# Expert tiles of a mixture-of-experts kernel: inner rows turned through DRAM and a VectorE block transpose

## The chip, the cores and the metric

One core of a Trainium2 chip runs the whole program as one launch. The metric is device time in microseconds of one execution. The kernel before has a median of 982.86 us in three runs (980.08 to 984.79); the execution that was profiled took 985.68 us.

## What is computed

2048 tokens of 512 numbers pass a retention-like cross-attention and then a feed-forward layer with 16 routed experts (four per token) and one shared pair, each in fp32. The change concerns the second part alone. Cut to what matters:

```python
def ffn(x, Wg, W1, W3, W2, Ws1, Ws3, Ws2):          # DIM 512, INTER 352, 16 experts, 4 per token
    scores = softmax(xt @ Wg.T)                      # two best groups of four, then four best experts
    h = silu(einsum('td,eid->eti', xt, W1)) * einsum('td,eid->eti', xt, W3)
    expert_out = einsum('eti,edi->etd', h, W2)
    y = einsum('etd,te->td', expert_out, combine)    # combine: the four weights of a token
    z = silu(xt @ Ws1.T) * (xt @ Ws3.T) @ Ws2.T      # shared, INTER 704
    return y + z
x = x + attention(layernorm(x), ctx)
x = x + ffn(layernorm(x))
```

## The kernel before

**Stages.** Attention fills the first 240 us. Then come three phases of one form: 16 tiles of 128 tokens for the first half of the shared pair (base 0 in the code, up to about 354 us), 80 tile slots for the routed experts (base NT, up to about 860 us), and 16 tiles for the second half of the shared pair (base NT + NR). Routing scatters the token rows, sorted by expert, into `xslot_d` in DRAM, and each expert's rows are filled up to whole tiles. Slots that no expert needs stand at the ends of the order; of slot 79, which is never needed, the up product runs and the down product does not. In the last phase GpSimd gathers each token's four rows from `yslot_d` and VectorE adds them with their weights.

**One tile.** Products in fp32 are made of three: each factor is split into a high part, rounded to the matmul's format, and a low part (high x high, high x low, low x high). SyncE loads the tile's 128 x 512 rows in four DMAs (`load_tile`, L394). VectorE turns 32 x 32 blocks into a PSUM bank (`x_turn`, L1403); the DMAs have put the blocks where this makes a full transpose. ScalarE writes the high part (`x_high`, L802), VectorE the low part (`x_low`, L1410). The *up product* (`up`, L1079 to L1081) is 24 matmuls, 12 into bank 2 and 12 into bank 3 (128 x 352 each). ScalarE takes silu of bank 2 (`silu_g`, L795), VectorE multiplies it with bank 3 to `hx`, the tile's inner rows (`h_mult`, L1394). TensorE turns `hx` with three transposes into bank 4 (`tr_h`, L1137, whose matmuls are at L885). ScalarE writes `hhi` (`h_high`, L838), VectorE `hlo` (`h_low`, L1416). The *down product* (`down`, L1131 to L1133) is nine matmuls of 128 x 512; ScalarE evacuates (`y_evac`, L845) and SyncE stores the rows (`store_y`, L418).

**Order.** `stream` (L94) writes each engine's order down by hand: one list of steps for each phase, and for each step how many tiles ahead of step s it runs; the middle of a phase is a loop of four tiles a pass (two on ScalarE). On TensorE step s is `down(s-1)`, `tr_h(s)`, `up(s+1)`. On SyncE it is the four x loads of tile s+4 and the y store of tile s-1. Each engine runs its list strictly in order and waits on semaphores (`h_ready`: hx written; `h_tr`: turned; `h_hi`, `h_lo`: split; `mm1`, `mm2`: up and down product done; `y_out`: evacuated). `hx`, `hhi` and `hlo` exist once, so a tile's transposes wait for `h_lo` of the tile before.

**Weights.** There are 18 sets (two shared, 16 experts) in two slots of `whi` and `wlo`. GpSimd's `split` (L526) makes high and low parts from `raw`, which also has two slots: it waits for the last up product of the set that used the slot (`mm1`), casts and subtracts W1 and W3 (L533, L535), waits for that set's last down product (`mm2`), casts and subtracts W2 (L537, L539), and then `next_raw` issues the DMA for the set two further on (L544, 2176 KB). In the program's DMA queues, GpSimd's transfers are q0, and SyncE's are q1.

Of the kernel before, what the change touches and what calls it, by code (L numbers as in the profile page):

```python
# [93 lines left out]
def stream(eng, phases, aheads, ring, ramp=2):  # L94

    most, least = max(aheads), min(aheads)
    starts = [sum(ph[0] for ph in phases[:i]) for i in range(len(phases) + 1)]

    def peeled(s):
        for i, ahead in enumerate(aheads):  # L100
            for p, (tiles, looped, fns, each_pass) in enumerate(phases):
                t = s + ahead - starts[p]
                if 0 <= t < tiles and fns[i]:
                    fns[i](t, t % ring, t // ring)

    at = -max(0, most)
    for p, (tiles, looped, fns, each_pass) in enumerate(phases):
# [6 lines left out]
        if hi > lo:  # L114
            with eng.Fori(0, (hi - lo) // ring) as j:
                if each_pass:
                    each_pass(j)
                for u in range(ring):
                    for i, ahead in enumerate(aheads):
                        t = lo - starts[p] + u + ahead  # L120
                        if fns[i]:
                            fns[i](ring * j + t, t % ring, j + t // ring)
            at = hi
# [5 lines left out]
def xattn_moe(nc, x, heads, wg, wo, gn, wr, wexp, tables, qdecay, out):  # L129
    outer = ExitStack()  # L130
    with outer:
# [110 lines left out]
        hhi = sb3("hhi", [P, IC * P], F32R)  # L242
        hlo = sb3("hlo", [P, IC * P], F32R)
# [10 lines left out]
        scat = sb3("scat", [P, XR, D], F32)  # L254

# [9 lines left out]
        yslot_d = nc.dram_tensor("yslot_d", [NR * P, D], F32, kind="Internal").ap()  # L265

# [38 lines left out]
        silu, h_ready, h_tr, h_hi, h_lo, h_pad = (sem(n) for n in ("silu", "h_ready", "h_tr", "h_hi", "h_lo", "h_pad"))  # L305
        mm2 = sem("mm2")
# [29 lines left out]
        def _(sp):  # L336
# [97 lines left out]
            def load_slots(t, r, turn):  # L434
# [7 lines left out]
                load_tile(NT, xslot_d)(t, r, turn)  # L442

            sp.wait_ge(y_zeroed, 16 * (NR - NT * TOPK) // 8)
            stream(sp, [(NR, True, (load_slots, store_y, None), None),
                        (NT, False, (load_tile(NT + NR, xn_d), None, store_out), None)], (XG, -1, -3), XG)
# [5 lines left out]
        def _(pool):  # L452
# [122 lines left out]
            for r in range(XR):  # L575
                pool.wait_ge(xn_stored[r], 16 * (NT // XR))
            pool.wait_ge(first_lo, NT)
# [54 lines left out]
        def _(act):  # L632
# [158 lines left out]
            def silu_g(base):  # L791
                def fn(t, p, half):
                    act.wait_ge(mm1, 2 + base + t + 1)
# [40 lines left out]
            def h_high(base):  # L834
                def fn(t, p, half):
                    act.wait_ge(h_tr, base + t + 1)
                    act.wait_ge(mm2, base + t)
                    act.activation(hhi[:, :], ps[:, 4, 0:IC * P], ACT.Copy).then_inc(h_hi, 1)  # L838
                return fn

            def y_evac(t, p, half):
                act.wait_ge(mm2, NT + t + 1)
                if type(t) is not int or t >= 2:
                    act.wait_ge(y_stored[p], 16 * half)
# [17 lines left out]
            def exponents(t, p, half):  # L862
                if type(t) is int and t == 5:
# [4 lines left out]
            pipeline(act, NT, [(1, x_high_on), (0, silu_on), (0, h_high(0)), (0, second_high), (0, exponents)], ramp=12)  # L868
            stream(act, [(NR, True, (x_high(NT), silu_g(NT), y_evac, h_high(NT)), None),
                         (NT, True, (x_high(NT + NR), silu_g(NT + NR), None, h_high(NT + NR)), None)], (1, 0, -1, 0), 2)  # L870
# [3 lines left out]
        def _(pe):  # L874
# [184 lines left out]
            def up(base, which, halves=(0, 1)):  # L1059
                def fn(t, r, turn):  # L1060
                    p = r % 2
                    a, need = which(t, 2 + r)
                    pe.wait_ge(x_lo, base + t + 1)
                    if 1 in halves:
# [7 lines left out]
                    for m in halves:  # L1072
                        if base == 0 and type(t) is int and t == 0:
# [42 lines left out]
            def down(base, which):  # L1116
                def fn(t, r, turn):
# [3 lines left out]
                    if base == NT and type(t) is int and t == NR - 1:  # L1121
                        pe.wait_ge(y_out, base + t + 1)
# [4 lines left out]
                    for k in range(IC):  # L1127
                        c = W13 + k * D
                        hh, hl = hhi[:, k * P:(k + 1) * P], hlo[:, k * P:(k + 1) * P]
# [7 lines left out]
            def tr_h(base):  # L1137
                def fn(t, p, half):
# [4 lines left out]
                    transposes(ps[:, 4, :], hx[:, :], IC, h_tr)  # L1143
# [20 lines left out]
            def up_on(t, r, turn):  # L1164
# [3 lines left out]
                elif type(t) is not int or t:  # L1168
                    up(0, first)(t, r, turn)

            up(0, first, (0,))(1, 1, 0)
            pipeline(pe, NT, [(-1, down(0, first)), (0, tr_h(0)), (1, up_on)], ring=XG, ramp=3)
            pe.wait_ge(rt_done, 1)
            stream(pe, [(NR, True, (down(NT, routed), tr_h(NT), up(NT, routed)), load_words),
                        (NT, True, (down(NT + NR, last), tr_h(NT + NR), up(NT + NR, last)), None)], (-1, 0, 1), XG)


        @block.vector
        def _(dve):
# [233 lines left out]
            def h_low(base):  # L1413
                def fn(t, p, half):
                    dve.wait_ge(h_hi, base + t + 1)
                    dve.tensor_tensor(hlo[:, :], ps[:, 4, 0:IC * P], hhi[:, :].bitcast(F32), ALU.subtract).then_inc(h_lo, 1)  # L1416
                return fn

# [143 lines left out]
            def x_low_r(t, r, turn):  # L1562
                if type(t) is not int or t >= 1:
                    x_low(NT)(t, r, turn)

            def expert_rows(t, r, turn):
                if type(t) is int and t == NT - 1:
                    x_turn(NT)(0, 0, 0)
                    x_low(NT)(0, 0, 0)
                    x_turn(NT)(1, 1, 0)  # L1570
# [54 lines left out]
            issued = {"comb": 0, "y_out": 2 + NT + NR}  # L1625

            def add_last(t, r, turn):
                p = r % 2
                dve.wait_ge(mm2, NT + NR + t + 1)
                if issued["comb"]:  # L1630
                    dve.wait_ge(comb, issued["comb"])
                dve.tensor_tensor(x1[:, t:t + 1, :], x1[:, t:t + 1, :], ps[:, 5 + p:6 + p, :], ALU.add).then_inc(y_out, 1)  # L1632
                issued["y_out"] += 1
# [89 lines left out]
```

## Time and profile before

| | before |
|---|---|
| median of 3 runs | 982.86 us (980.08 to 984.79) |
| the profiled execution, its own time | 985.68 us |
| its span | 984.1 us |
| granted TensorE clock, mean | 0.988 |
| TensorE busy (matmuls) | 942.4 us, 96% |
| VectorE busy | 517.8 us, 53% |
| GpSimd busy | 485.6 us, 49% |
| ScalarE busy | 332.9 us, 34% |
| DMA queue q1 (SyncE), share of 16 engines | 33.9% |
| DMA queue q0 (GpSimd), share of 16 engines | 23.5% |

The span is the profiled part of one execution; its own time is 1.6 us longer. Busy shares are means over stages with different limits. Instructions that issue DMAs, waits and register operations count as no engine's busy time, so the page has no such share for SyncE; its queue is read from its timeline. In the rows, `SPq` and `POOLq` are the instruction queues of SyncE and GpSimd, and `[1.51 <-DVE hx]` behind a row is the idle time before it and what ended that.

### The profile page before, as it was taken

The page shows a single profiled execution, that of the slowest core. Times are in us where ns is not written, and L with a number is a line of the kernel's source. Part 1 is how long each engine was busy: PE and PEld are TensorE (multiplying, and loading weights), DVE is VectorE, ACT ScalarE, POOL GpSimd, SP SyncE. Part 2 cuts the span into 40 slices and gives each one's busy share as a digit, 9 for nine tenths or more (in the row PEclk, how much of TensorE's full clock was granted, in tenths as well). Part 3 has the DMA queues.
Part 4 walks back from the last instruction along what each step waited for, and adds up shares of the span by engine and source line. Part 5 has one row for each costly group of instructions (what it writes and reads, how often), then busy time and mean ns, then how long its engine had stood idle before and what let it go on. Part 6 is the DMA issues. An engine that isn't in the chain of part 4 may idle for free. (4 is left out here: it accounts for less than half of the span.)

```text
span 984.1 us, 19017 instructions
## 1 busy us (share of the span) xinstructions
PE 942.4 (96%) x5226; PEld 837.7 (85%) x5227; DVE 517.8 (53%) x1026; ACT 332.9 (34%) x711; POOL 485.6 (49%) x345
## 2 busy tenths in 40 slices
PE   8999997999899989999999999999999999996998
PEld 5777885788789978999999999999999999986887
DVE  6656667988875533333333333333333333365796
ACT  4465553454143213332223332333333223321121
POOL 1146667771366681435455553355555532345660
PEclk9999999999999999999999999999999999997999
DMA  6749995573767747245525555545555322586872
GB/s 217 252 140 407 390 343 205 194 210 109 241 225 256 244 170 270 72 169 176 176 85 176 176 176 173 173 159 172 169 172 174 102 85 85 149 215 192 232 218 83
DMA packets 120646, 187.85 MB, mean 191 GB/s; under 512 B 13600, under 2 KB 71072, under 8 KB 117920
## 3 DMA queue, kind: packets, MB, share of 16 engines
q1 hardware_dynamic: 106704, 107.96, 33.9%
q0 software_dynamic: 13904, 79.44, 23.5%
q8 instruction: 18, 0.29, 0.1%
q14 instruction: 20, 0.16, 0.1%
HBM read 111.85 MB, written 75.50 MB: 190 GB/s over the span
## 5 line engine op out<-in xcount | busy, mean ns | idle before, releaser
L1079 PE MATMUL ps<-whi,xhi 128*128 (+1 forms) x896 | 301.3, 336 | 1.8 <-issue 1.2
L1081 PE MATMUL ps<-whi,xlo 128*128 (+1 forms) x896 | 291.5, 325 | 0.0
L1080 PE MATMUL ps<-wlo,xhi 128*128 (+1 forms) x896 | 291.1, 325 | 0.0
L1079 PEld LDWEIGHTS ps<-whi,xhi 128*128 128x128 f32 x896 | 170.9, 191 | 2.9 <-issue 1.9
L1080 PEld LDWEIGHTS ps<-wlo,xhi 128*128 128x128 f32 x896 | 171.5, 191 | 0.0
L1081 PEld LDWEIGHTS ps<-whi,xlo 128*128 128x128 f32 x896 | 170.4, 190 | 0.0
L795 ACT ACTIVATE sg<-ps 128x352 f32<-128x352 f32 x112 | 52.1, 465 | 319.8 <-PE ps L1081 284.9
L1394 DVE TENSOR_TENSOR hx<-ps,sg 128x352 f32<-128x352 f32 x112 | 58.7, 524 | 192.7 <-ACT sg L795 172.7
L1416 DVE TENSOR_TENSOR hlo<-ps,hhi 128x384 fp32r<-128x384 f32 x112 | 62.3, 557 | 168.2 <-ACT hhi L838 166.7
L533 POOL CAST whi<-raw 128x2816 fp32r<-128x2816 f32 x16 | 40.6, 2536 | 216.1 <-PE ps L1081 216.1
L1131 PE MATMUL ps<-whi,hhi 128*128 (+1 forms) x333 | 132.5, 398 | 3.3 <-DVE hlo L1416 2.0
L1133 PE MATMUL ps<-whi,hlo 128*128 (+1 forms) x333 | 131.9, 396 | 0.0
L1132 PE MATMUL ps<-wlo,hhi 128*128 (+1 forms) x333 | 131.1, 394 | 0.0
L626 POOL DMA_INDIRECT raw<-yslot_d,sloti x64 | 66.5, 1038 | 77.6 <-DMA yslot_d<-ysb 29.2
L535 POOL TENSOR_TENSOR wlo<-raw,whi 128x2816 fp32r<-128x2816 f32 x16 | 100.4, 6278 | 2.4 <-POOL whi L533 0.2
L845 ACT ACTIVATE ysb<-ps 128x512 f32<-128x512 f32 x80 | 47.9, 599 | 130.6 <-PE ps L1133 128.8
L592 POOL DMA_INDIRECT xslot_d<-scat,sloti x64 | 63.3, 990 | 49.6 <-issue 17.2
L1403 DVE STREAM_TRANSPOSE ps<-xg 128x512 f32<-128x512 f32 x112 | 80.5, 719 | 6.8 <-DMA xg<-xslot_d 6.8
L1131 PEld LDWEIGHTS ps<-whi,hhi 128*128 128x128 f32 x333 | 62.9, 189 | 16.0 <-issue 3.1
L838 ACT ACTIVATE hhi<-ps 128x384 fp32r<-128x384 f32 x112 | 54.6, 487 | 64.2 <-PE ps L885 53.1
L1410 DVE TENSOR_TENSOR xlo<-ps,xhi 128x512 fp32r<-128x512 f32 x112 | 75.1, 671 | 1.8 <-ACT xhi L802 1.8
L1133 PEld LDWEIGHTS ps<-whi,hlo 128*128 128x128 f32 x333 | 62.5, 188 | 14.4
(189 smaller groups left out, 1412.3 us busy)
## 6 DMA issues: line engine op xcount, KB each, us to landing
raw<-wexp_in POOLq DMA_DIRECT2D x18, 2176.0 KB, 9.2
xslot_d<-zero SPq DMA_DIRECT2D x10, 2048.0 KB, 21.8
xg<-xslot_d SPq DMA_DIRECT2D x320, 64.0 KB
yslot_d<-ysb SPq DMA_DIRECT2D x80, 256.0 KB
xg<-xn_d SPq DMA_DIRECT2D x128, 64.0 KB
xq<-x_in SPq DMA_DIRECT2D x16, 256.0 KB, 3.2
gate_d<-gate_out SPq DMA_DIRECT2D x16, 256.0 KB, 2.4
yslot_d<-zero SPq DMA_DIRECT2D x2, 2048.0 KB, 18.9
```

Of the source, the lines that this page charges most:

```text
L535: pool.tensor_tensor(wlo[:, p, up], raw[:, p, up], whi[:, p, up].bitcast(F32), ALU.subtract).then_inc(w13_ready, 1)
L592: pool.indirect_dma_start(out=xslot_d, out_offset=bass.IndirectOffsetOnAxis(ap=sloti[:, t * TOPK + k:t * TOPK + k + 1], axis=0), in_=scat[ ...
L626: pool.indirect_dma_start(out=gath[:, t % GR, k, :], out_offset=None, in_=yslot_d, in_offset=bass.IndirectOffsetOnAxis(ap=sloti[:, t * TOP ...
L1079: pe.matmul(ps[:, 2 + m, 0:INTER], xh, wh, start=(k == 0), stop=False)
L1080: pe.matmul(ps[:, 2 + m, 0:INTER], xh, wl, start=False, stop=False)
L1081: mm = pe.matmul(ps[:, 2 + m, 0:INTER], xl, wh, start=False, stop=(k == KT - 1))
L1131: pe.matmul(ps[:, 5 + p, :], hh, wh, start=(k == 0), stop=False)
L1132: pe.matmul(ps[:, 5 + p, :], hh, wl, start=False, stop=False)
L1133: mm = pe.matmul(ps[:, 5 + p, :], hl, wh, start=False, stop=(k == IC - 1))
L1403: dve.transpose(ps[:, p, :], xg[:, r, :].rearrange("p (c k j) -> p k c j", c=NQ, k=KT)).then_inc(x_tr, 1)
L1410: dve.tensor_tensor(xlo[:, p, :], ps[:, p, :], xhi[:, p, :].bitcast(F32), ALU.subtract).then_inc(x_lo, 1)
L1416: dve.tensor_tensor(hlo[:, :], ps[:, 4, 0:IC * P], hhi[:, :].bitcast(F32), ALU.subtract).then_inc(h_lo, 1)
```

## The change

For the 80 expert slots the three TensorE transposes go. VectorE writes the inner rows to `hrow` (two buffers) as rows. SyncE stores them to `h_d` in DRAM (`store_h`, one DMA of 128 x 384, 192 KB), a ring of four tiles, and loads them back in four DMAs (`load_h`, 32 x 4 pieces of 96 numbers each) to `hblk`, also a ring of four, in the block order that one VectorE block transpose of 128 x 384 (`h_turn`) makes into a full transpose. The columns come out in another order than from TensorE; the host permutes the rows of the experts' W2 to fit. `hhi` and `hlo` get two buffers each. Shared tiles of both phases keep the TensorE transposes.

The orders change with it; `stream` now takes each phase's own steps. In the expert phase, step s is on TensorE `down(s-2)`, `up(s+2)`, so that between a tile's up product and its down product stand three other up products and three other down products; on VectorE `h_row(s)`, `h_turn(s-2)`, `x_turn(s+2)`, `h_low(s-2)`, `x_low(s+2)`; on ScalarE `silu(s)`, `h_high(s-2)`, `x_high(s+2)`, `y_evac(s-3)`; on SyncE `store_h(s)`, the x loads of s+6, `store_y(s-3)`, `load_h(s)`. In the second shared phase it is `tr_h(s)`, `down(s-1)`, `up(s+2)`. Slot 79 is now left out on every engine.

```diff
+        hrow = sb3("hrow", [P, 2, IC * P], F32)
+        hblk = sb3("hblk", [P, XG, IC * P], F32)
...
+        h_d = nc.dram_tensor("h_d", [XG * P, IC * P], F32, kind="Internal").ap()
...
+            def store_h(t, r, turn):
...
+                hold(sp, h_ready, NT + t + 1)
+                if type(t) is not int or t >= XG:
+                    hold(sp, h_loaded[r], 16 * NQ * turn)
+                sp.dma_start(h_d[r * P:(r + 1) * P, :], hrow[:, r % 2, :]).then_inc(h_stored[r], 16)
+
+            def load_h(t, r, turn):
...
+                hold(sp, h_stored[r], 16 * (turn + 1))
+                if type(t) is not int or t >= XG:
+                    hold(sp, h_tr, NT + t - XG + 1)
+                blocks = h_d[r * P:(r + 1) * P, :].rearrange("(c i) (q n) -> i q c n", i=Q, q=NQ)
+                for q in range(NQ):
+                    sp.dma_start(hblk[q * Q:(q + 1) * Q, r, :].rearrange("i (c n) -> i c n", c=NQ),
+                                 blocks[:, q, :, :]).then_inc(h_loaded[r], 16)
...
-            stream(sp, [(NR, True, (load_slots, store_y, None), None),
-                        (NT, False, (load_tile(NT + NR, xn_d), None, store_out), None)], (XG, -1, -3), XG)
+            stream(sp, [(NR, True, [(0, store_h), (XG + 2, load_slots), (-3, store_y), (0, load_h)], None),
+                        (NT, False, [(0, None), (XG + 2, load_tile(NT + NR, xn_d)), (-4, store_out), (0, None)], None)], XG)
...
-            stream(act, [(NR, True, (x_high(NT), silu_g(NT), y_evac, h_high(NT)), None),
-                         (NT, True, (x_high(NT + NR), silu_g(NT + NR), None, h_high(NT + NR)), None)], (1, 0, -1, 0), 2)
+            stream(act, [(NR, True, [(0, silu_g(NT)), (-2, h_high(NT)), (2, x_high_e), (-3, y_evac)], None),
+                         (NT, True, [(0, silu_g(NT + NR)), (-1, h_high(NT + NR)), (2, x_high(NT + NR)), (0, None)], None)], 2)
...
                     if base == NT and type(t) is int and t == NR - 1:
+                        pe.wait_ge(mm1, 2 + base + t)
                         pe.sem_inc(mm1, 1)
                         return
...
-            stream(pe, [(NR, True, (down(NT, routed), tr_h(NT), up(NT, routed)), load_words),
-                        (NT, True, (down(NT + NR, last), tr_h(NT + NR), up(NT + NR, last)), None)], (-1, 0, 1), XG)
+            stream(pe, [(NR, True, [(0, None), (-2, down(NT, routed)), (2, up_e)], load_words),
+                        (NT, True, [(0, tr_h(NT + NR)), (-1, down(NT + NR, last)), (2, up(NT + NR, last))], None)], XG)
...
+            def h_row(base):
...
+                    dve.wait_ge(silu, base + t + 1)
...
+                            dve.wait_ge(h_stored[(r + 2) % XG], 16 * (turn + r // 2))
...
+                    dve.tensor_tensor(hrow[:, r % 2, 0:INTER], ps[:, 3, 0:INTER], sg[:, :], ALU.mult).then_inc(h_ready, 1)
...
+            def h_turn(t, r, turn):
...
+                dve.wait_ge(h_loaded[r], 16 * NQ * (turn + 1))
+                dve.wait_ge(h_lo, NT + t)
+                dve.transpose(ps[:, 4, 0:IC * P], hblk[:, r, :].rearrange("p (c k j) -> p k c j", c=NQ, k=IC)).then_inc(h_tr, 1)
...
+            stream(dve, [(NR, True, [(0, h_row(NT)), (-2, h_turn), (0, None), (2, x_turn_r), (-2, h_low(NT)), (0, None), (2, x_low_r),
+                                     (0, None), (0, None), (0, None)], None),
...
+        if turned:
+            down = down.reshape(NQ, IC, Q, D).transpose(1, 0, 2, 3).reshape(IC * P, D)
```

The change moves instructions at two places of which the prediction speaks. The first is SyncE, in the loop over expert tiles, here one tile of four (ISA and REGISTER_ALU rows set registers; `xg` are the x tiles). Before:

```order
L394 ISA [waits x_tr]
L394 DMA xg<-xslot_d 32x4x128
L394 ISA
L394 DMA xg<-xslot_d 32x4x128
L394 ISA
L394 DMA xg<-xslot_d 32x4x128
L394 ISA
L394 DMA xg<-xslot_d 32x4x128
L417 REGISTER_ALU
L418 ISA [waits y_out]
L418 DMA yslot_d<-ysb 128x512
```

Of the change, the same place, in two pieces. First the inner rows' store and the x loads:

```order
L336 ISA [waits h_ready,c_loaded]
L459 DMA h_d<-hrow 128x384 [waits h_loaded2,c_loaded]
L400 REGISTER_ALU
L403 ISA [waits x_tr]
L403 DMA xg<-xslot_d 32x4x128
L403 ISA
L403 DMA xg<-xslot_d 32x4x128
L403 ISA
L403 DMA xg<-xslot_d 32x4x128
L403 ISA
L403 DMA xg<-xslot_d 32x4x128
L426 REGISTER_ALU
```

Then, right behind, the y store and the load back:

```order
L427 ISA [waits y_out]
L427 DMA yslot_d<-ysb 128x512
L336 ISA
L336 ISA [waits h_stored2,c_loaded]
L469 DMA hblk<-h_d 32x4x96 [waits h_tr,c_loaded]
L469 DMA hblk<-h_d 32x4x96 x3
L336 ISA
L459 DMA h_d<-hrow 128x384 [waits h_ready,c_loaded,h_loaded3]
```

A tile had five DMAs and now has ten; the load back waits for the store at the head of its own step, and the next tile's store stands behind it.

The second place is TensorE, in its loop over expert tiles, between the end of one tile's down product and the start of an up product (`const` is the identity that turns a block). Before:

```order
L1132 REGISTER_ALU
L1132 MATMUL ps<-wlo,hhi 128x512
L1133 MATMUL ps<-whi,hlo 128x512
L885 MATMUL ps<-const,hx 128x128 [waits h_lo,h_ready]
L885 MATMUL ps<-const,hx 128x128 x2
L1063 REGISTER_ALU
L1071 REGISTER_ALU [waits h_ready,x_lo]
L1079 ISA [waits w13_ready]
L1079 MATMUL ps<-whi,xhi 128x352
L1080 REGISTER_ALU
```

Of the change, the same place:

```order
L1189 REGISTER_ALU
L1189 MATMUL ps<-wlo,hhi 128x512
L1190 MATMUL ps<-whi,hlo 128x512
L1117 REGISTER_ALU
L1119 REGISTER_ALU [waits x_lo]
L1126 REGISTER_ALU [waits h_ready]
L1136 ISA [waits w13_ready]
L1136 MATMUL ps<-whi,xhi 128x352
L1137 REGISTER_ALU
L1137 MATMUL ps<-wlo,xhi 128x352
```

The three transposes and the wait for `h_lo` at them are gone from between the two products; the up product that follows is that of the tile four behind the down product's in the order, where before it was two.

## Rows read from the trace of the kernel before

**Rows 1.** Window: length, busy of PE, PEld, DVE, ACT, POOL, PEclk, DMA share, GB/s; groups.
```profile
420.00:820.00 400.00, 400.00 (x2295) 370.22 (x2294) 146.49 (x256) 123.85 (x256) 201.61 (x70) 1.00 0.46 156
...
L885 PE MATMUL ps<-const,hx 128*128 128x128 f32 x192 | 31.3, 271 | 0.0
...
L544 POOL DMA_DIRECT2D raw<-wexp_in x13 | 7.4, 568 | 9.6 <-POOL wlo L539 9.6
```

**Rows 2.** Timeline of PE, one tile's transposes: start, duration, instruction.
```profile
602.40 0.39 PE L1131 MATMUL ps<-whi,hhi 128*128 x1
...
604.49 0.49 PE L885 MATMUL ps<-const,hx 128*128 128x128 f32 x3
604.74 0.41 PE L1079 MATMUL ps<-whi,xhi 128*128 x1
604.98 0.32 PE L1080 MATMUL ps<-wlo,xhi 128*128 x1
605.14 0.32 PE L1081 MATMUL ps<-whi,xlo 128*128 x1
```

**Rows 3.** Timeline of SP's queue, 599 to 635 us; one x load's issue, 420:800.
```profile
599.94 2.27 SPq L394 DMA_DIRECT2D xg<-xslot_d  x4
...
618.13 0.37 SPq L418 DMA_DIRECT2D yslot_d<-ysb  x1
619.05 1.83 SPq L394 DMA_DIRECT2D xg<-xslot_d  x4
624.47 0.37 SPq L418 DMA_DIRECT2D yslot_d<-ysb  x1
625.12 2.60 SPq L394 DMA_DIRECT2D xg<-xslot_d  x4
...
631.30 3.05 SPq L394 DMA_DIRECT2D xg<-xslot_d  x4
...
L394 SPq DMA_DIRECT2D xg<-xslot_d x240: 316/317/1494, 423.9 to 795.9; - x120
```

**Rows 4.** Timelines of ACT and DVE, one tile's h chain.
```profile
605.18 0.48 ACT L838 ACTIVATE hhi<-ps 128x384 fp32r<-128x384 f32 x1
...
603.10 0.53 DVE L1394 TENSOR_TENSOR hx<-ps,sg 128x352 f32<-128x352 f32 x1 [1.81 <-ACT sg L795]
605.70 0.56 DVE L1416 TENSOR_TENSOR hlo<-ps,hhi 128x384 fp32r<-128x384 f32 x1 [2.08 <-ACT hhi L838]
```

**Rows 5.** The page's DMA issues: KB each, median us from issue to landing.
```profile
xq<-x_in SPq DMA_DIRECT2D x16, 256.0 KB, 3.2
gate_d<-gate_out SPq DMA_DIRECT2D x16, 256.0 KB, 2.4
```

**Rows 6.** Timeline of POOL, one weight set; landing of all weight loads at L544.
```profile
608.97 2.54 POOL L533 CAST whi<-raw 128x2816 fp32r<-128x2816 f32 x1 [16.09 <-PE ps L1081]
...
617.88 1.46 POOL L537 CAST whi<-raw 128x1536 fp32r<-128x1536 f32 x1
...
623.74 0.57 POOL L544 DMA_DIRECT2D raw<-wexp_in  x1 [0.75 <-POOL wlo L539]
...
DMA to landing us min/median/max: 8.5/9.5/15.5
```

**Rows 7.** DMA queues (packets, MB, share), 374:385, then 386:390.
```profile
q0 software_dynamic: 250, 4.07, 93.3%
q1 hardware_dynamic: 229, 0.11, 3.9%
...
q1 hardware_dynamic: 1496, 1.06, 85.9%
```

**Rows 8.** Timeline of POOL, the first two weight loads of experts.
```profile
372.35 0.61 POOL L607 DMA_DIRECT2D raw<-wexp_in  x1
373.01 0.58 POOL L544 DMA_DIRECT2D raw<-wexp_in  x1
```

**Rows 9.** Timeline of DVE behind them.
```profile
388.73 0.73 DVE L1403 STREAM_TRANSPOSE ps<-xg 128x512 f32<-128x512 f32 x1 [4.29 <-DMA xg<-xslot_d]
```

More of the change, by code:

```diff
@@ L99, in peeled @@
     def peeled(s):
-        for i, ahead in enumerate(aheads):
-            for p, (tiles, looped, fns, each_pass) in enumerate(phases):
+        for i in range(len(phases[0][2])):
+            for p, (tiles, looped, parts, each_pass) in enumerate(phases):
+                ahead, fn = parts[i]
                 t = s + ahead - starts[p]
-                if 0 <= t < tiles and fns[i]:
-                    fns[i](t, t % ring, t // ring)
+                if 0 <= t < tiles and fn:
+                    fn(t, t % ring, t // ring)
     at = -max(0, most)
-    for p, (tiles, looped, fns, each_pass) in enumerate(phases):
+    for p, (tiles, looped, parts, each_pass) in enumerate(phases):
         lo = starts[p] + min(max(0, ramp - least), tiles)
@@ L305, in xattn_moe @@
         silu, h_ready, h_tr, h_hi, h_lo, h_pad = (sem(n) for n in ("silu", "h_ready", "h_tr", "h_hi", "h_lo", "h_pad"))
+        h_stored = [sem(f"h_stored{r}") for r in range(XG)]
+        h_loaded = [sem(f"h_loaded{r}") for r in range(XG)]
         mm2 = sem("mm2")
@@ L792, in fn @@
                 def fn(t, p, half):
+                    if base == NT and type(t) is int and t == NR - 1:
+                        act.wait_ge(silu, base + t)
+                        act.sem_inc(silu, 1)
+                        return
                     act.wait_ge(mm1, 2 + base + t + 1)
@@ L842, in y_evac @@
                 act.wait_ge(mm2, NT + t + 1)
+                if type(t) is int and t == NR - 1:
+                    act.wait_ge(y_out, 2 + NT + t)
+                    act.sem_inc(y_out, 1)
+                    return
                 if type(t) is not int or t >= 2:
@@ L1061, in fn @@
                     p = r % 2
-                    a, need = which(t, 2 + r)
+                    a, need = which(t, XG + (r + 2) % XG)
+                    two = base == NT and type(t) is int and t in (2, 3)
                     pe.wait_ge(x_lo, base + t + 1)
-                    if 1 in halves:
+                    if 1 in halves and not two:
                         pe.wait_ge(h_ready, base + t)
@@ L1072, in fn @@
                     for m in halves:
+                        if two and m:
+                            pe.wait_ge(h_ready, base + t)
                         if base == 0 and type(t) is int and t == 0:
@@ L1142, in fn @@
                     pe.wait_ge(h_lo, base + t)
[L1143 removed]
+                    transposes(ps[:, 4, :], hrow[:, p % 2, :] if base else hx[:, :], IC, h_tr)
                 return fn
```

108 lines of the change are left out of this document (80 added, 28 removed).

## The prediction

> **What bounds the kernel now.** I read the page's busy times first, then single stages, then each engine in the stage that is longest. By the page (the table above) TensorE is busy for 96% of the span; between 420 and 820 us, inside the expert tiles, for all of it, at a granted clock of 1.00 [rows 1]. So there the tile period is TensorE's own time: 64 tiles (192 transposes, three to a tile) and 13 weight loads in 400 us [rows 1], 6.25 us a tile and 4.92 tiles or 30.77 us per weight load. The timeline splits the period: down products start at 602.40, the three transposes at 604.49, the next up product at 604.74 [rows 2]. The transposes take 0.25 us, and the first up matmul 0.24 instead of the 0.16 of the next (604.98 to 605.14): 0.33 us per tile.
>
> SyncE's queue issues per tile a y store and four x loads. The store's step takes 0.65 us (624.47 to 625.12); four loads span 1.83 us with a last issue of 0.317, so one every 0.505 and 2.02 for four; a loop pass adds 0.27 once in four tiles (618.13 to 619.05 instead of 0.65) [rows 3]. That is 2.74 of 6.25 us; it has room.
>
> **The change, part by part.** *Removed on TensorE.* Three transposes in 80 expert tiles: 80 x 0.33 = 26.4 us. Slot 79 is also skipped: its up product, 24 matmuls at 0.16 [rows 2], is 3.84 us. All of it is on the path before. The period that TensorE alone asks for falls to 5.92 us.
>
> *Added on VectorE and ScalarE.* h_turn is a block transpose of 128x384; the 128x512 one takes 0.73 us [rows 9], so three quarters, 0.55. VectorE is busy 146.5 of 400 us [rows 1], 2.3 us a tile; 2.9 of 5.92 costs nothing by itself. The rest only changes places. If VectorE's order held it up, the wait would show at up products, since x_turn stands behind h_turn; that is the price of a late h below.
>
> *The way through DRAM.* h_row ends 0.53 us after a start that is 0.7 behind the down product's first matmul (603.10 against 602.40) [rows 2, 4], so 1.23 behind the up product. Its down product comes after three other up products and three other down products, 3 x 5.92 = 17.8 us behind the up product. Turning and splitting take 0.55 + 0.48 + 0.56 = 1.6 [rows 4]; this leaves 15.0 us for store and load. Such transfers land 2.4 us (a store of 256 KB) and 3.2 us (a load of 256 KB) behind their issue [rows 5]. With no other traffic this is covered, three times over. What is not covered is the queue.
>
> *SyncE's queue.* store_h is one more DMA (0.65 us, as the y store), load_h four of 32 x 4 pieces (2.02, as x loads of the same 32 x 4 pieces). Per tile: 0.65 + 2.02 + 0.65 + 2.02 + 0.07 = 5.41 of 5.92 us. What issuing the shorter pieces costs no row shows: between half of an x group (4.4 in all) and the 2.27 of the group at 599.94 [rows 3] (5.7). I take 5.41, the row of the same piece count. Beside the issue stands the transfer, for which I go by the 3.2 us of a 256 KB load [rows 5]. The Trainium skill (DMA: Bandwidth & Descriptors, "Specifications") gives 512 B as the least transfer for line rate, with a read-modify-write below it; h pieces are 96 numbers, 384 B, and no row of this kernel shows such packets. As an estimate by that page, an h load at half rate would land 3.2 us later, and where it stands with a weight load, once each, the sum below would be up to 13 x 3.2 = 42 us higher.
>
> *What is queued behind load_h.* The queue is in order, and load_h(s) waits for h_stored(s), 3.3 us behind the issue of store_h(s). Undisturbed (2.4) there is no wait. But a weight load takes 8.5 / 9.5 / 15.5 us from issue to landing [rows 6], longer than a tile. While two of them ran, the small transfers got 229 packets beside the 250 large ones in 11 us, and 1496 in the 4 us from 386 us on, with the weights landed [rows 7]. An h store is 128 packets, and in front of it in the same queue stand up to 512 of an x group: a store issued into a weight load lands when that has landed, plus (512 + 128) / 1496 x 4 = 1.7 us: 11.2 us behind the weight load's issue. Meanwhile x loads, y stores and later h stores stand behind the waiting load_h. The x groups themselves also issue more slowly then, 2.60 and 3.05 us against 1.83 [rows 3]: up to 2.0 us per weight load, 0.44 in the mildest case (599.94). I take 1.2, half way.
>
> With u the time from the weight load's issue to the store's, load_h is due at u + 3.3 + 1.0 and waits 6.9 - u. Since a weight load is longer than a period, one store always falls into it, u from 0 to 5.92: a wait between 6.9 and 1.0 us. What sets u: the weights' second half is split after the last down product of the set before in that slot, and this now ends 3 x 3.84 + 4 x 2.08 = 19.8 us behind its up product, so the casts at L537 move from 8.9 us behind L533 (617.88 against 608.97) [rows 6] to about 20, and the weight load's issue goes from 14.8 to about 26. In periods of 5.92 this puts one store 1 us ahead of the issue and the next at u = 4.9. A slip of 1 us turns 2 of waiting into 6.9, so I don't trust the phase and take the mean, 3.9, with both ends for the range. The move of the split alone is hidden: a set's down products come four tiles later.
>
> *Sum for SyncE, per weight load:* 4.92 x 5.41 = 26.6, + 1.2 + 3.9 = 31.7 us. TensorE would ask for 30.77 - 4.92 x 0.33 = 29.1. So the queue becomes the bound, 0.9 us above the 30.77 of before: 13 x 0.9 = **+11.7 us**, in place of 13 x 1.6 saved.
>
> *The start.* Two weight loads are issued at 372.35 and 373.01 [rows 8]; already before, an x load held VectorE 4.29 us after them [rows 9]. A store issued then lands after both, some 9.5 us later than above. That is most of the 15 us of room; store, load and the wait for the queue need the rest. Between 0 (the room just does) and +10 (all of it shows), taken the middle, **+5**.
>
> *The end.* The last y stores come up to two up products (7.7 us) later in TensorE's order, and the gather of the combine waits for them. Its combines are spread over the second shared phase, 16 tiles long, so I take 0, bounds 0 and +7.7.
>
> *Sum.* 985.7 (own time of the profiled execution) + 11.7 + 5 - 5.3 (the 16 other expert tiles x 0.33) - 3.8 = 993.3. The median of the runs shown is 0.29% below the profiled one, so 990; I take **989 us**, since the kind phase pulls to that side.
>
> **Rivals.** *A, TensorE stays the bound.* For it: 100% busy, and the queue's plain sum is below the period. It holds if the wait is under 1.3 us per weight load (29.1 - 26.6 - 1.2), that is if a store gets through a weight load or the phase is the kind one. Then 985.7 - 26.4 - 3.8 = 955.5, **953** at the median. Against it: 229 packets in 11 us. The Trainium skill (DMA: Bandwidth & Descriptors, "Issuing engines are not separate DMA queues") says that the time a sequencer needs to initiate a DMA is usually small relative to the DMA itself. By that rule this rival would be the forecast; rows 3 speak against it, with 1.83 us for issuing 256 KB.
>
> *B, the queue is bound harder.* If SyncE's lateness keeps stores at the early part of the weight loads, the wait is nearer 5.5 than 3.9 and the start costs 10: 985.7 + 13 x (33.3 - 30.8) + 10 - 9.1 = 1019, **1016**. It decides from 5 us of wait per weight load. h pieces that move slowly would act the same way.
>
> *C, the removed time was not there.* If the transposes overlap what comes before and after, only slot 79 goes: 982.9 - 3.8 = **979**. Against it: the starts in rows 2.
>
> **How the numbers follow.** Forecast (queue-bound, wait 2.2 to 5.0 us) 0.48, its own range 968 to 1004; A 0.32; B 0.14; C 0.06. A measurement of this kernel tells about 0.5% from no change, 978 to 988. Faster: A 0.32, the forecast's low part 0.05, half of C 0.03: 0.40. Same: 0.15 + 0.03 = 0.18. Slower: 0.28 + 0.14 = 0.42. The range takes in A with what may be saved beside it (950) and half of B (1010).
>
> **What would show it.** Right: TensorE below 100% between 420 and 820 us, with gaps once per weight load in front of down products (for hlo) or up products (for xlo); SyncE waiting at load_h for DMA hrow to h_d some 4 us once per weight load; four x issues of 2 us or more in those tiles; L537 some 20 us behind L533. Wrong: TensorE still 100% busy with a period of 5.92 us (A), or 6.25 (C); waits at load_h in tiles without a weight load, or h loads that land much later than 3.2 us (B).

## The result and the profile after

The changed kernel takes 1027.01 us (median of 10 runs, 1024.33 to 1032.4) against 983.79 us of the kernel before (10 runs): a ratio of 1.0451, 95% interval 1.0421 to 1.0482. It is slower by 43 us. 989 us were predicted, with a range up to 1010. The profiled execution took 1028.3 us, its span is 1026.8. All ratios here are of fast runs alone, so one of turn_three_behind's four runs, 1.8% above its fastest, is in that kernel's median and not in its ratio.

The windows view of the kernel after, in the stretch of rows 1 (us, then busy time of each engine with its instructions, granted clock, DMA share, GB/s):

```profile
core 0: us, PE busy (x) PEld busy (x) DVE busy (x) ACT busy (x) POOL busy (x), PEclk, DMA share, GB/s
420.00:820.00 400.00, 367.32 (x1948) 335.51 (x1947) 170.64 (x295) 119.91 (x236) 189.97 (x66) 0.97 0.67 207
```

TensorE, which was busy for all of the 400 us [rows 1], now is for 367, its clock is 0.97 in place of 1.00, and its transposes are gone: it waits. The timeline of TensorE in the kernel after (start, duration, instruction, idle time before it and what ended that), four places: the first expert's down product, two neighbours in a quiet stretch, and the first matmuls of two down products 62 tiles apart:

```profile
388.37 0.78 PE L1188 MATMUL ps<-whi,hhi 128*128 x1 [11.99 <-DVE hlo L1485]
...
420.04 0.39 PE L1188 MATMUL ps<-whi,hhi_odd 128*128 x1
...
650.80 0.39 PE L1188 MATMUL ps<-whi,hhi_odd 128*128 x1
...
656.73 0.39 PE L1188 MATMUL ps<-whi,hhi 128*128 x1
...
838.48 0.39 PE L1188 MATMUL ps<-whi,hhi_odd 128*128 x1
```

Between 650.80 and 656.73 lie 5.93 us: in a tile without disturbance the period is what was worked out for TensorE alone, 5.92. Between 420.04 and 838.48 lie 62 tiles in 418.4 us, 6.75 us each. What is lost lies between the quiet tiles. The timeline of SyncE's queue, kernel after, shows where; a weight load is issued at 621.19:

```profile
621.17 0.37 SPq L427 DMA_DIRECT2D yslot_d<-ysb  x1
621.84 2.33 SPq L469 DMA_DIRECT2D hblk<-h_d  x4
624.96 0.34 SPq L459 DMA_DIRECT2D h_d<-hrow  x1
625.58 3.04 SPq L403 DMA_DIRECT2D xg<-xslot_d  x4
628.88 1.05 SPq L427 DMA_DIRECT2D yslot_d<-ysb  x1
634.43 1.74 SPq L469 DMA_DIRECT2D hblk<-h_d  x4
636.51 0.34 SPq L459 DMA_DIRECT2D h_d<-hrow  x1
637.12 1.85 SPq L403 DMA_DIRECT2D xg<-xslot_d  x4
639.18 0.37 SPq L427 DMA_DIRECT2D yslot_d<-ysb  x1
639.89 1.75 SPq L469 DMA_DIRECT2D hblk<-h_d  x4
642.03 0.34 SPq L459 DMA_DIRECT2D h_d<-hrow  x1
...
647.70 0.34 SPq L459 DMA_DIRECT2D h_d<-hrow  x1
...
653.60 0.34 SPq L459 DMA_DIRECT2D h_d<-hrow  x1
...
659.22 0.34 SPq L459 DMA_DIRECT2D h_d<-hrow  x1
```

SyncE issues load_h (L469) from 621.84 on, just behind the weight load, then the store of the next tile (624.96), x loads that take 3.04 us in place of 1.85, a y store of 1.05 us. Then it stands still until 634.43: load_h waits for the store. The waits view of SyncE's queue, 420 to 840 us (us in total, times, longest):

```profile
SPq L338 <- DMA h_d<-hrow: 53.6, 13, 6.2
```

One wait per weight load, 13 of them, 4.1 us each. Beside it the view has one wait of 0.4 us and none for VectorE's h rows: in this stretch SyncE is held up by its own issues and by the store it waits for, and by next to nothing else. VectorE, same stretch, kernel after:

```profile
625.62 0.53 DVE L1508 TENSOR_TENSOR hrow<-ps,sg 128x352 f32<-128x352 f32 x1 [2.83 <-ACT sg L830]
634.01 0.59 DVE L1516 STREAM_TRANSPOSE ps<-hblk 128x384 f32<-128x384 f32 x1 [7.87 <-DMA hblk<-h_d]
634.52 0.68 DVE L1469 STREAM_TRANSPOSE ps<-xg 128x512 f32<-128x512 f32 x1
```

The h load that was issued with the weight load lands near 634, some 12 us later. VectorE stands at h_turn for 7.87 us, with x_turn (634.52) behind it, and TensorE in turn gets its next down product late:

```profile
636.23 0.79 PE L1188 MATMUL ps<-whi,hhi_odd 128*128 x1 [5.30 <-DVE hlo_odd L1485]
```

From 636.51 on no wait of SyncE is shown. Its steps begin, by their stores, at 636.51, 642.03, ..., 659.22: 22.7 us for four tiles, **5.68 us a tile**. The next weight load is issued at 659.07, as the view of GpSimd shows (the second row is the cast of the second half of the weights, idle before it while it waits for the last down product of the set before):

```profile
621.19 0.57 POOL L572 DMA_DIRECT2D raw<-wexp_in  x1 [0.74 <-POOL wlo L567]
...
653.18 1.48 POOL L565 CAST whi<-raw 128x1536 fp32r<-128x1536 f32 x1 [19.17 <-PE ps L1190]
...
659.07 0.57 POOL L572 DMA_DIRECT2D raw<-wexp_in  x1 [0.75 <-POOL wlo L567]
```

In the four tiles between, SyncE has made up 4 x (5.92 - 5.68) = 1 us of what it lost.

### The profile page after: what moved, and what is told of

Read it like the earlier page. It is cut to its first block, busy times and chain, and to the rows that moved or that the text cites. A ratio compares the mean times of both kernels' runs of the same rounds, so it can differ in the third digit from the quotient of the medians.

```text
span 1026.8 us, 19649 instructions
## 1 busy us (share of the span) xinstructions
PE 935.1 (91%) x4962; PEld 824.9 (80%) x4963; DVE 562.3 (55%) x1103; ACT 339.6 (33%) x708; POOL 489.3 (48%) x346
## 4 chain that ended last, share of the span: by engine, by line
PE 36%; SPq 22%; issue 13%; DMA 13%; DVE 10%; ACT 3%; POOL 2%; ACTq 0%; DVEq 0%; POOLq 0%
SPq L469 9%; SPq L403 8%; DMA h_d<-hrow 7%; PE ps L1136 6%; PE ps L1137 6%; PE ps L1138 6%; DMA hblk<-h_d 5%; PE ps L1188 4%; PE ps L1190 3%; PE ps L1189 3%; SPq L427 2%; SPq L459 1%; SPq L336 1%; PE ps L991 1%; PE ps L1004 1%
## 5 line engine op out<-in xcount | busy, mean ns | idle before, releaser
L1136 PE MATMUL ps<-whi,xhi 128*128 (+1 forms) x888 | 294.6, 332 | 21.1 <-issue 20.5
L1508 DVE TENSOR_TENSOR hrow<-ps,sg 128x352 f32<-128x352 f32 x95 | 49.8, 524 | 214.4 <-ACT sg L830 203.2
L565 POOL CAST whi<-raw 128x1536 fp32r<-128x1536 f32 x16 | 23.5, 1469 | 185.5 <-PE ps L1190 185.5
L1188 PE MATMUL ps<-whi,hhi_odd 128*128 (+1 forms) x165 | 70.1, 425 | 35.0 <-DVE hlo_odd L1485 34.9
L1516 DVE STREAM_TRANSPOSE ps<-hblk 128x384 f32<-128x384 f32 x79 | 46.4, 587 | 94.9 <-DMA hblk<-h_d 94.9
L837 ACT ACTIVATE xhi<-ps 128x512 fp32r<-128x512 f32 x112 | 66.9, 598 | 50.5 <-DVE ps L1469 32.1
L1188 PE MATMUL ps<-whi,hhi 128*128 (+1 forms) x168 | 69.6, 414 | 14.5 <-DVE hlo L1485 12.8
L876 ACT ACTIVATE hhi_odd<-ps 128x384 fp32r<-128x384 f32 x55 | 27.0, 491 | 133.2 <-DVE ps L1516 116.2
L1190 PE MATMUL ps<-whi,hlo_odd 128*128 (+1 forms) x165 | 68.6, 416 | 0.5 <-issue 0.5
L1189 PE MATMUL ps<-wlo,hhi 128*128 (+1 forms) x168 | 67.1, 399 | 1.8 <-issue 1.8
```

The lines of the kernel that those rows point to most:

```text
L1136: pe.matmul(ps[:, 2 + m, 0:INTER], xh, wh, start=(k == 0), stop=False)
L1188: pe.matmul(ps[:, 5 + p, :], hh, wh, start=(k == 0), stop=False)
L1189: pe.matmul(ps[:, 5 + p, :], hh, wl, start=False, stop=False)
L1190: mm = pe.matmul(ps[:, 5 + p, :], hl, wh, start=False, stop=(k == IC - 1))
```

## The experiments

The theories, as the expectations number them: 1, a weight load holds back the h load, and h_turn has too little room for that; 2, SyncE's throughput is the bound, the sum of its issues and its wait for the h store; 3, the 384-byte pieces are slow; 4 (formed after the first four runs), every ring on the way has too little room. All kernels are timed against the kernel before on the same chip; ratios are to that, with 95% intervals.

**no_weight_loads.** Of each weight load issued at L572, 64 of 4352 columns are loaded.

```diff
-                pool.dma_start(raw[:, p, :], wexp[bass.ds(o + 2, 1), :, :].rearrange("a p n -> p (a n)")).then_inc(raw_loaded[p], 16)
+                pool.dma_start(raw[:, p, 0:64], wexp[bass.ds(o + 2, 1), :, 0:64].rearrange("a p n -> p (a n)")).then_inc(raw_loaded[p], 16)
```

> The changed kernel with the 14 weight loads issued at L572 cut to 64 of 4352 columns (the products then use old weights; nothing else is left out). Theory 1 (a weight load holds the packets of an h load back, h_turn stands two steps behind h_row and in front of the next x_turn, so TensorE stalls some 3.6 us per weight load, 13 x 3.6 = 47): the 13 stalls go, part of the stall at the start too, the end stays as long as it is: 965 to 985 us. Theory 2 (SyncE's sum of issues and its wait for the h store bound it): the wait goes, the issues (5.4 to 5.55 us a tile) stay under TensorE's 5.92: the same 965 to 985. Theory 3 (the 384-byte pieces of the h loads are slow by themselves, weight load or not): gaps remain in most tiles, over 1000 us.

975.67 us, ratio 0.9912 (0.9878 to 0.9946). The windows view of this kernel, same columns as above:

```profile
420.00:820.00 400.00, 399.68 (x2207) 369.04 (x2206) 190.44 (x335) 136.76 (x268) 205.43 (x71) 1.00 0.53 155
```

TensorE is the bound again, at full clock, with all ten DMAs a tile and their 384-byte pieces in place. So neither the pieces (theory 3) nor the issues are too much alone; it takes the weight load. Theories 1 and 2 both stand.

**weight_loads_in_8.** The same bytes in eight DMAs of columns each, the two weight loads at the start too.

```diff
+PARTS = 8
...
-                pool.dma_start(raw[:, p, :], wexp[bass.ds(o + 2, 1), :, :].rearrange("a p n -> p (a n)")).then_inc(raw_loaded[p], 16)
+                for c in range(0, WCOL, WCOL // PARTS):
+                    pool.dma_start(raw[:, p, c:c + WCOL // PARTS], wexp[bass.ds(o + 2, 1), :, c:c + WCOL // PARTS].rearrange("a p n -> p (a n)")).then_inc(raw_loaded[p], 16)
...
```

> The changed kernel with each expert weight load issued as 8 DMAs of 544 columns (2176 bytes a piece instead of 17408), the same bytes. Theory 1: what holds the h packets is that one of them goes for one large packet; with pieces an eighth as long the h load lands some us later at most, the stalls of 3.6 us per weight load fall under 1.5: 985 to 1005 us. If the weight load holds the others by its bytes and not by its packets: 1020 to 1035. Theory 2: SyncE still waits for the h store, but the store lands earlier too, 990 to 1010; its x issues stay slow. Theory 3: no change, 1020 to 1035.

1012.22 us, ratio 1.0267 (1.0221 to 1.0312): 15 us off by the medians (18 by the ratios), where 22 to 42 were expected by theory 1; theory 2's 990 to 1010 was just missed too. SyncE's wait for the store (same view as above) is 49.1 us in 19 pieces, the longest 5.6, in place of 53.6. Splitting the weight load helps a little, and the larger part stays.

**turn_three_behind.** h_turn, h_high, h_low and the down product a step later, the y store too; the ends of the phase are adapted.

```diff
-            stream(sp, [(NR, True, [(0, store_h), (XG + 2, load_slots), (-3, store_y), (0, load_h)], None),
+            stream(sp, [(NR, True, [(0, store_h), (XG + 2, load_slots), (-4, store_y), (0, load_h)], None),
...
-            stream(act, [(NR, True, [(0, silu_g(NT)), (-2, h_high(NT)), (2, x_high_e), (-3, y_evac)], None),
+            stream(act, [(NR, True, [(-4, y_late), (0, silu_g(NT)), (-3, h_high(NT)), (2, x_high_e), (-4, y_early)], None),
...
-            stream(pe, [(NR, True, [(0, None), (-2, down(NT, routed)), (2, up_e)], load_words),
+            stream(pe, [(NR, True, [(-3, down(NT, routed)), (0, None), (2, up_e)], load_words),
...
-            stream(dve, [(NR, True, [(0, h_row(NT)), (-2, h_turn), (0, None), (2, x_turn_r), (-2, h_low(NT)), (0, None), (2, x_low_r),
+            stream(dve, [(NR, True, [(0, h_row(NT)), (-3, h_turn), (0, None), (2, x_turn_r), (-3, h_low(NT)), (0, None), (2, x_low_r),
...
```

> The changed kernel with h_turn, h_high, h_low, the down product three steps behind instead of two (y_evac and store_y four); SyncE's list is otherwise the same. Theory 1: an h load has 5.9 us more until VectorE wants it, the stalls of 3.6 us per weight load go or fall under 0.5, the start's by half; the y stores come a step later (up to 6 us at the end): 975 to 995 us. Theory 2 (SyncE's throughput): its issues and its wait for the store are what they were: 1020 to 1035. Theory 3: as theory 2.

1026.09 us, ratio 1.0387 (1.0296 to 1.0478): no change that can be told from the noise. Theory 1 falls: it expected 975 to 995 from 5.9 us more for the h load. The wait has moved from h_turn to h_row, as the waits view of this kernel shows (420 to 820 us):

```profile
DVE hrow L1517 <- DMA h_d<-hrow: 61.8, 11, 8.6
```

**h_load_in_rows.** The four h loads read whole rows, a quarter of the packets; the inner columns then stand in a wrong order.

```diff
-                blocks = h_d[r * P:(r + 1) * P, :].rearrange("(c i) (q n) -> i q c n", i=Q, q=NQ)
                 for q in range(NQ):
-                    sp.dma_start(hblk[q * Q:(q + 1) * Q, r, :].rearrange("i (c n) -> i c n", c=NQ),
-                                 blocks[:, q, :, :]).then_inc(h_loaded[r], 16)
+                    sp.dma_start(hblk[q * Q:(q + 1) * Q, r, :], h_d[r * P + q * Q:r * P + (q + 1) * Q, :]).then_inc(h_loaded[r], 16)
```

> The changed kernel with the four h loads reading whole rows (32 rows of 1536 bytes each instead of 128 pieces of 384; the inner columns then stand in a wrong order). The number of DMAs is the same, the packets are a quarter. Theory 3 (small pieces): 960 to 1000 us. Theory 1: the load still stands behind the x group and the weight load's packets, so it lands with the weight load: 1010 to 1030. Theory 2: if the issue's price goes by pieces, SyncE saves up to 1.5 us a tile and the wait for the store stays: 990 to 1015.

1022.38 us, ratio 1.0373 (1.0331 to 1.0415). Packets four times as long are worth 5 us by the medians, 8 by the ratios: theory 3 falls. Theory 2's 990 to 1015 hung on cheaper issues; four loads are issued in 1.73 us here, as in the changed kernel (1.75).

**three_behind_hrow4** and **three_behind_deep.** On top of turn_three_behind, four buffers of hrow; then also load_h one step later, at the head of SyncE's list.

```diff
-        hrow = sb3("hrow", [P, 2, IC * P], F32)
+        hrow = sb3("hrow", [P, XG, IC * P], F32)
...
-            stream(sp, [(NR, True, [(0, store_h), (XG + 2, load_slots), (-4, store_y), (0, load_h)], None),
+            stream(sp, [(NR, True, [(-1, load_h), (0, store_h), (XG + 2, load_slots), (-4, store_y)], None),
...
```

> turn_three_behind with four buffers of hrow instead of two, so that h_row waits for the store of four tiles before. In turn_three_behind VectorE waited 61.8 us at h_row for a store. Theory 2 (SyncE's throughput: its issues and its wait at load_h): h rows wait elsewhere, no change, 1018 to 1032. Theory 4 (every ring that the h rows pass has too little room for the 10 us in which a weight load holds small transfers, and SyncE, waiting at load_h, hands the delay on to the next store and the x loads): one ring opened, one wait left: 1000 to 1020.

> three_behind_hrow4 with load_h(s-1) at the head of SyncE's step s in place of load_h(s) at its end, so that the store has a whole step to land before SyncE wants it; the number of DMAs is the same. Theory 4: SyncE no longer waits, all rings have 10 us: 970 to 990. Theory 2 in its narrow form (the sum of SyncE's issues alone is too much): no change, 1018 to 1032. If the wait at load_h moves to the turn (the load has less time now): 1000 to 1020.

1023.53 us (1.0411, 1.0352 to 1.0471) and 1021.53 us (1.0378, 1.0325 to 1.0432): no room that I gave the h rows gave time that can be told from the noise. SyncE's waits in three_behind_deep, 420 to 820 us:

```profile
SPq L338 <- DMA h_d<-hrow: 42.5, 13, 5.7
```

Even with a whole step in between, it still waits 3.3 us per weight load. Theory 4 falls too, as far as these rings go.

**h_load_in_one.** One h load of whole rows in place of the four of h_load_in_rows: the same bytes, the same 128 rows. Shown against the changed kernel:

```diff
-                for q in range(NQ):
-                    sp.dma_start(hblk[q * Q:(q + 1) * Q, r, :].rearrange("i (c n) -> i c n", c=NQ),
-                                 blocks[:, q, :, :]).then_inc(h_loaded[r], 16)
+                sp.dma_start(hblk[:, r, :], h_d[r * P:(r + 1) * P, :]).then_inc(h_loaded[r], 16)
...
```

> The changed kernel with one h load of 128 x 1536 bytes in place of four of 32 x 4 x 384 (the inner columns then stand in a wrong order): SyncE's step shortens by some 1.4 us of 5.4. Theory 2: SyncE has 1.9 us to spare in each tile instead of 0.5, makes up a wait of 4.6 us within three tiles, and the stalls fall under 1 us per weight load: 975 to 995. Theory 4: the wait and the late landing stay, what the packets save is what h_load_in_rows saved: 1010 to 1025.

979.16 us, ratio 0.9963 (0.9939 to 0.9988). Three issues fewer in a tile are worth 43 us against h_load_in_rows. Theory 2 stands, in the form that it is the issues that leave SyncE no time to make up what a weight load costs it.

**combine_later.** `LAG, PACE = 3, 10` in place of `1, 9`, in the changed kernel.

> The changed kernel with the combine two steps later in the last phase (LAG 3, PACE 10 instead of 1, 9). If the 13 us that the last phase got longer come from VectorE waiting for gathers that start 17 us later against TensorE's order (11.6 us of waits for them, three of them): these waits go, 1012 to 1020. If they come from something else in that phase (code loading, the order of tr_h and down): 1024 to 1030.

1023.05 us, 1017.13 to 1029.98 (1.0392, 1.0317 to 1.0466): 4 us under the changed kernel, with intervals that overlap. Open.

**h_load_contiguous.** The same saving with the columns in the right order: the store writes four blocks of columns, the load is contiguous, h_turn writes with a stride.

```diff
-                sp.dma_start(h_d[r * P:(r + 1) * P, :], hrow[:, r % 2, :]).then_inc(h_stored[r], 16)
+                sp.dma_start(h_d[r * NQ:(r + 1) * NQ, :, :].rearrange("q p n -> p q n"), hrow[:, r % 2, :].rearrange("p (q n) -> p q n", q=NQ)).then_inc(h_stored[r], 16)
...
+                sp.dma_start(hblk[:, r, :], h_d[r * NQ:(r + 1) * NQ, :, :].rearrange("q (i c) n -> (q i) (c n)", c=NQ)).then_inc(h_loaded[r], 16)
...
-                dve.transpose(ps[:, 4, 0:IC * P], hblk[:, r, :].rearrange("p (c k j) -> p k c j", c=NQ, k=IC)).then_inc(h_tr, 1)
+                dve.transpose(ps[:, 4, 0:IC * P].rearrange("p (k i c) -> p k c i", k=IC, c=NQ), hblk[:, r, :].rearrange("p (c k j) -> p k c j", c=NQ, k=IC)).then_inc(h_tr, 1)
```

> The changed kernel with the rearrangement moved from the load to the store and to h_turn: store_h is one DMA that writes 384-byte pieces (four blocks of columns, each with the 128 rows in order), load_h one DMA of 128 x 1536 contiguous bytes, and h_turn writes its columns with a stride of four so that the row order comes out as it was. SyncE issues 7 DMAs a tile in place of 10, bytes as before. Theory 2 (SyncE's issues, one DMA some 0.5 us whatever its size): as h_load_in_one, 975 to 985 us. If small pieces matter after all, now in the store, or the strided turn is slow: 990 to 1010.

977.31 us, ratio 0.9937 (0.9914 to 0.9961). Windows, SyncE's waits (420 to 820 us) and SyncE's timeline of this kernel:

```profile
420.00:820.00 400.00, 398.54 (x2198) 368.01 (x2197) 192.02 (x335) 136.78 (x268) 208.36 (x72) 1.00 0.74 225
```

```profile
SPq L338 <- DVE hrow L1505: 47.3, 41, 1.6
SPq L338 <- DMA h_d<-hrow: 26.3, 13, 2.4
```

```profile
654.17 0.35 SPq L467 DMA_DIRECT2D hblk<-h_d  x1
655.98 0.37 SPq L459 DMA_DIRECT2D h_d<-hrow  x1
657.06 1.89 SPq L403 DMA_DIRECT2D xg<-xslot_d  x4
659.15 0.37 SPq L427 DMA_DIRECT2D yslot_d<-ysb  x1
659.87 0.35 SPq L467 DMA_DIRECT2D hblk<-h_d  x1
...
773.12 0.37 SPq L459 DMA_DIRECT2D h_d<-hrow  x1
...
777.39 0.37 SPq L459 DMA_DIRECT2D h_d<-hrow  x1
...
781.66 0.37 SPq L459 DMA_DIRECT2D h_d<-hrow  x1
```

SyncE is early now: it waits for VectorE's h rows (47.3 us, 41 times), and from the end of load_h to the next store 1.5 us go by (654.17 + 0.35 to 655.98). Where it does come late, behind a weight load, its steps begin 4.27 us apart (the stores at 773.12, 777.39, 781.66), not 5.68, so it makes up 1.65 us in each. The wait for the store behind weight loads is still there, half as long as in the changed kernel (26.3 us in 13), and costs TensorE next to nothing. The DMA engines are busier than in the changed kernel (0.74 against 0.67).

**h_contiguous_in_4.** h_load_contiguous with that one load as four.

```diff
-                sp.dma_start(hblk[:, r, :], h_d[r * NQ:(r + 1) * NQ, :, :].rearrange("q (i c) n -> (q i) (c n)", c=NQ)).then_inc(h_loaded[r], 16)
+                for q in range(NQ):
+                    sp.dma_start(hblk[q * Q:(q + 1) * Q, r, :], h_d[r * NQ + q, :, :].rearrange("(i c) n -> i (c n)", c=NQ)).then_inc(h_loaded[r], 16)
...
```

> h_load_contiguous with its one h load issued as four of 32 x 1536 bytes: the same bytes, the same packets, the same order in memory; SyncE issues three DMAs more in each tile, some 1.5 us. Theory 2 (the number of SyncE's issues): the stalls at weight loads come back, 1010 to 1030 us. If it was the layout that helped: 975 to 985.

1028.44 us, ratio 1.0452 (1.0417 to 1.0486). The same bytes in the same order, three issues more a tile: 51 us, all of the changed kernel's loss and more. Behind a weight load its steps do not shorten: the stores at 640.79, 646.50, 652.43 and 658.08 stand 5.76 us apart. Windows and SyncE's waits, as above:

```profile
420.00:820.00 400.00, 367.20 (x1939) 335.19 (x1938) 171.12 (x295) 120.14 (x236) 189.35 (x66) 0.96 0.69 208
```

```profile
SPq L338 <- DMA h_d<-hrow: 51.3, 13, 6.0
```

No run issues the three DMAs from another engine, which would part SyncE's own time from what four DMAs cost elsewhere; SyncE's steps, 4.27 us against 5.76 with the same bytes, speak for its own time.

**h_contiguous_apart** and **h_contiguous_all.** The second of the two weight loads at the start waits for the sixth expert up product (by the count of `mm1`; the expectation says the seventh), so that it is issued at 394.00 us, 22 behind the first; then also the later combine. Shown against h_load_contiguous:

```diff
+                    pool.wait_ge(mm1, 2 + NT + 6)
                 next_raw(o + 2, p)
...
-LAG, PACE = 1, 9
+LAG, PACE = 3, 10
```

> h_load_contiguous, and the second of the two weight loads that are issued within 0.7 us at the start of the expert tiles (372 us) waits for the seventh expert up product. If these two together make the stall of 9 to 12 us before the second down product of an expert: 3 to 10 us faster than h_load_contiguous. If that stall comes from the first of them alone, or from x loads that wait for the scatter: within 2 us of it.

> h_contiguous_apart with the combine two steps later in the last phase (LAG 3, PACE 10), as in combine_later, which took 4 us off the median of the changed kernel. Waits for gathers at the end: 2 to 6 us faster than h_contiguous_apart, 965 to 975, under the kernel before. If the end waits for code loading: no change.

970.54 us (0.987, 0.9842 to 0.9898) and 969.18 us (0.9862, 0.9834 to 0.9889). The two weight loads together make most of the stall at the start: TensorE's timeline of h_load_contiguous, then of h_contiguous_apart, at the second expert's down product:

```profile
393.09 0.79 PE L1185 MATMUL ps<-whi,hhi_odd 128*128 x1 [10.21 <-DVE hlo_odd L1482]
```

```profile
385.96 0.69 PE L1186 MATMUL ps<-whi,hhi_odd 128*128 x1 [3.14 <-DVE hlo_odd L1483]
```

The later combine shows no difference here (1.4 us, where 2 to 6 were expected). h_contiguous_all is under both kernels, by 15 us and by 58.

## Why the prediction was wrong

The direction of the likeliest case was right (slower, and SyncE's queue as the bound); the size was not, and the time lies outside the range. Against the kernel before, in profiled executions, the sum had +7.6 us (985.7 to 993.3); measured are +42.7 (1028.3). Point by point:

- *Removed on TensorE.* Right for a quiet tile: 5.93 us for 5.92 predicted. On the average it is less than taken: where TensorE is the bound, 60 tiles take 6.28 us each before (420.11 to 796.66) and 6.01 in h_load_contiguous (419.54 to 780.06), 0.27 us a tile in place of 0.33, or some 5 us over 80 tiles.
- *The wait at load_h.* Right: 4.1 us per weight load (53.6 in 13) for 3.9. Together with slower x issues 5.1 were predicted. Measured over 62 tiles: 418.4 - 62 x 5.68 = 66.2, in 13 weight loads 5.1.
- *The sum of SyncE's issues.* **This step failed:** 5.68 us a tile, not 5.41. From 636.51 on the steps take 0.61 (store), 2.06 (x loads), 0.71 (y store) and 2.14 us (load_h) to the next DMA, 5.52 in all, and the tiles behind it 5.67, 5.90 and 5.62, with the pass of the loop in one of them; taken were 0.65, 2.02, 0.65, 2.02 and 0.07, from a list with fewer waits between its DMAs [rows 3]. That these waits make the difference is argued, not shown. The room in a tile was 0.24 us (0.33 against the mean period of 6.01), not 0.51: over 62 tiles 0.27 x 62 = 17 us. The upper bound of this term, 5.7, stood in the prediction; it was not carried into the range together with the wait.
- *The start.* Mis-sized. From the last shared down product (353.25) to the second expert's (396.36) 43.1 us pass for two down and four up products, 2 x 2.08 + 4 x 3.84 = 19.5: 23.6 are lost, 11.99 of them in the wait at 388.37. Before, from 351.85 to 394.91, 43.1 us held five down and six up products and five transposes, 10.4 + 23.0 + 1.7: 8.0 were lost. So +15.6 for +5. h_contiguous_apart shows, on h_load_contiguous, that the second weight load beside the first is a large part of it.
- *The end.* Taken at 0. After the last expert down product (901.34 in the kernel after, with two of the 16 shared up products already done; 859.40 before, with none) 125.5 us follow, before 124.7: 7.7 + 0.8 = 8.5 us longer like for like. VectorE now waits for gathers three times, as its timeline in the kernel after shows:

```profile
911.42 0.75 DVE L1747 SCALAR_TENSOR_TENSOR res<-raw,top,res 128x512 f32<-128x512 f32 x1 [2.86 <-DMA raw<-yslot_d,sloti]
...
921.34 0.75 DVE L1747 SCALAR_TENSOR_TENSOR res<-raw,top,res 128x512 f32<-128x512 f32 x1 [4.60 <-DMA raw<-yslot_d,sloti]
...
931.06 0.75 DVE L1747 SCALAR_TENSOR_TENSOR res<-raw,top,res 128x512 f32<-128x512 f32 x1 [4.17 <-DMA raw<-yslot_d,sloti]
```

These are 11.6 us. In combine_later's trace all three are gone, and from its last expert down product (904.60) to the end it takes 120.1 us, 5.4 less; in h_contiguous_all it is 117.7 against 122.5 of h_contiguous_apart. So they seem to be the larger part of this loss, but these are single executions, which came to that product some 3 us later, and the medians moved by only 4 us, inside the noise, and by 1.4.

17 + 10.6 + 8.5 = 36 against the 35 us by which the sum was short.

- *What SyncE's lateness waits behind.* The prediction saw the store and the wait at load_h. It gave the h row 15 us until its down product; but h_turn stands in VectorE's order two steps, 11.8 us, behind h_row, in front of x_turn. That is where the trace shows the stall. It was my first theory of the loss, and turn_three_behind refutes it: with SyncE late by throughput, the wait only moves.
- *Rival A* came out wherever SyncE had fewer issues or no weight load: 977.3 and 975.7 us, TensorE at 398.5 and 399.7 of 400 us. They are not 953: in h_load_contiguous the start (354.81 to 401.80) still loses 13.6 us more than before and the end (854.92 to 975.4) 3.5, counted as above, and the transposes gave 5 less; with these, 955.5 becomes 977.6, and the profiled execution took 976.9.
- *Rival B.* Its 1016 is the nearest number, in part by luck: its condition, 5 us of wait at load_h, was not met (4.1), and its cost at the start, 10 us, was passed (15.6).
- *The rule beside rival A.* The Trainium skill (DMA: Bandwidth & Descriptors, "Issuing engines are not separate DMA queues") calls the time to initiate a DMA usually small relative to the DMA itself. Here the measurement decides against it: an issue takes some 0.5 us of SyncE, an h load of 48 KB lands 2.0 us behind its issue by the profile's list of DMA issues, and three issues a tile are worth 51 us.
- *The 512-byte rule.* The Trainium skill (DMA: Bandwidth & Descriptors, "Specifications") gives 512 B as the least transfer for line rate. Here packets of 1536 in place of 384 bytes gave 5 to 8 us (h_load_in_rows), not the 42 of the prediction's estimate; a load of 192 KB in one DMA of such rows lands in 2.5 us.
- *The second half of the weights* moved as said: it starts 19 to 23 us behind the first half, and 28 once, at 653.18, where GpSimd had waited 19.17 us for the down product; no down product is named as waiting for it.

## What to carry to other kernels

An engine that only issues DMAs has a period too: add up its steps for one tile, registers and loop passes included, and compare it with the tile's period. What counts is the room that is left, since a recurring hold-up (here 5 us per weight load) is only made up out of that room: at 0.24 to 0.33 us a tile most of it is paid, at 1.65 us (three issues fewer) next to none. Where such a queue is the bound, merge its DMAs (move the rearrangement into the other end of the transfer, or into an access pattern that some engine reads or writes anyway) before giving buffers more room.

## What was unexpected

- A strided write of h_turn (four elements apart, in PSUM) costs nothing: 585 ns a call in h_load_contiguous, 587 in the changed kernel.
- An issue on SyncE costs much the same for 32 x 4 pieces of 384 bytes (four in 1.75 us), for 32 rows of 1536 bytes (four in 1.73 us in h_contiguous_in_4) and for one DMA of 128 such rows (0.35 us): in these rows it goes by the DMA, not by its size.
- Splitting a weight load into eight DMAs took 15 us off, although its bytes and the issues of SyncE stayed. From 420 to 820 us GpSimd's queue then moves its 28.97 MB in 8320 packets in place of 1872, and GpSimd issues a load over 4.7 us in place of 0.6. Which of the two helps the small transfers, no run tells apart; either matters less than SyncE's issues do.
